# Attention: seven PSUM banks instead of three for the scores of the last 17 steps

## The edit

From the place WIDE on, which is the first score behind the last maxima (pass 30, tile 36), places go round seven banks: 3 to 6 and then the three of the old ring. The first four of these places wait for all maxima to be read; every later one waits until ScalarE has emptied the place seven before it. The transposed shift and the sums use the new numbering too, and readers take their bank from the same function. The instructions and their order on each engine stay.

```diff
@@ -94,6 +94,15 @@
+WIDE = place_score(PASSES - 2, (STEPS - (AHEAD - STEPS)) * STEP_TILES)
+WIDE_BANKS = [3, 4, 5, 6] + [(WIDE + i) % RING_BANKS for i in range(RING_BANKS)]
+
+
+def bank_of(place):
+    return place % RING_BANKS if place < WIDE else WIDE_BANKS[(place - WIDE) % len(WIDE_BANKS)]
...
             def wait_bank(place):
-                if place >= RING_BANKS:
+                if place >= WIDE + 4:
+                    pe.wait_ge(S["exp_done"], place - len(WIDE_BANKS) + 1)
+                elif place >= WIDE:
+                    pe.wait_ge(S["max_free"], 2 * MAX_STEPS)
+                elif place >= RING_BANKS:
                     pe.wait_ge(S["exp_done"], place - RING_BANKS + 1)
...
             def score(n, t):
                 place = place_score(n, t)
                 wait_bank(place)
-                pe.matmul(ps[:, place % RING_BANKS, :], kbuf[(n // 2) % 3][0:ROWS, t * P:(t + 1) * P], qbuf[n % 3][0:ROWS, :],
+                pe.matmul(ps[:, bank_of(place), :], kbuf[(n // 2) % 3][0:ROWS, t * P:(t + 1) * P], qbuf[n % 3][0:ROWS, :],
                           start=True, stop=True).then_inc(S["score_ready"], 1)
...
-                    act.activation(probs[:, u % SLOTS, :], ps[:, place % RING_BANKS, :], ACT.Exp, scale=SCALE)\
+                    act.activation(probs[:, u % SLOTS, :], ps[:, bank_of(place), :], ACT.Exp, scale=SCALE)\
                        .then_inc(S["exp_done"], 1)
```

More of the change, by code:

```diff
@@ L592, in values @@
                 for k in range(key_tiles_of(c)):
-                    last = pe.matmul(ps[:, place % RING_BANKS, k * P:(k + 1) * P],
+                    last = pe.matmul(ps[:, bank_of(place), k * P:(k + 1) * P],
                                      c_T[:, (4 * c + k) * P:(4 * c + k + 1) * P], w_v[:, :], start=True, stop=True)
@@ L600, in turn_shift @@
                 pe.wait_ge(S["split_done"], n + 1)
-                pe.transpose(ps[0:3 * HT, place % RING_BANKS, 0:P], shift_cols[:, :, :].rearrange("p a t -> p (a t)"),
+                pe.transpose(ps[0:3 * HT, bank_of(place), 0:P], shift_cols[:, :, :].rearrange("p a t -> p (a t)"),
                              ident[:, :]).then_inc(S["score_ready"], 1)
@@ L669, in sums @@
                 for t in range(HT):
-                    last = pe.matmul(ps[:, place % RING_BANKS, t * DV:(t + 1) * DV], acc_sb[:, t * P:(t + 1) * P], sel[:, 0:DV],
+                    last = pe.matmul(ps[:, bank_of(place), t * DV:(t + 1) * DV], acc_sb[:, t * P:(t + 1) * P], sel[:, 0:DV],
                                      start=True, stop=True)
@@ L1007, in copy_values @@
                 act.copy(v9[:, 4 * c:4 * c + key_tiles_of(c), :, 0:DH],
-                         ps[:, place % RING_BANKS, 0:w].rearrange("p (t h d) -> p t h d", h=HEADS, d=DH))\
+                         ps[:, bank_of(place), 0:w].rearrange("p (t h d) -> p t h d", h=HEADS, d=DH))\
                    .then_inc(S["exp_done"], 1)
@@ L1015, in copy_shift @@
                 act.wait_ge(S["score_ready"], place + 1)
-                act.copy(shift_rows[:, :], ps[0:3 * HT, place % RING_BANKS, 0:P]).then_inc(S["exp_done"], 1)
+                act.copy(shift_rows[:, :], ps[0:3 * HT, bank_of(place), 0:P]).then_inc(S["exp_done"], 1)
             def copy_acc(n):
@@ L1025, in copy_sums @@
                 act.copy(osum[:, half * HT:(half + 1) * HT, h, :],
-                         ps[:, place % RING_BANKS, 0:HT * DV].rearrange("p (t d) -> p t d", d=DV)).then_inc(S["exp_done"], 1)
+                         ps[:, bank_of(place), 0:HT * DV].rearrange("p (t d) -> p t d", d=DV)).then_inc(S["exp_done"], 1)
             def exponentials(n, s):
```

## The computation

```python
q = split_heads(layernorm(x) @ Wq + bq)          # 16 heads, 1024 x 8
k = split_heads(ctx @ Wk + bk)                   # 16 heads, 6404 x 8
v = split_heads(ctx @ Wv + bv)
logits = einsum('bhqd,bhkd->bhqk', q, k) / sqrt(8) + mask * -1e9
ctx_out = einsum('bhqk,bhkd->bhqd', softmax(logits), v)
x = x + merge_heads(ctx_out) @ Wo + bo
# then: x + mixture of experts, x + second cross-attention, x + second mixture of experts
```

## The kernel as it stood

| what | value |
|---|---|
| time, median of 3 runs | 1862.65 us (1860.94 to 1866.44) |
| the profiled execution | 1861.22 us, span 1859.6 us |
| TensorE, VectorE, ScalarE busy | 1726.4, 1306.0, 1151.0 us |
| chain that ended last, by engine | PE 85%, DVE 5%, issue 4%, ACT 3% |
| scores, line 651 | 1632 matmuls, mean 383 ns |
| exponentials, line 1035 | 1632, mean 602 ns, 299.8 us idle before them |
| weighings, line 658 | 3264 matmuls for 1632 tiles, mean 596 ns |

### Its profile

The page is one execution under the profiler, slowest core; times in us unless marked ns, Lnnn a source line. Parts: engine busy times, 40 slices in busy tenths (PEclk is TensorE's granted clock), DMA queues, the critical chain, the costliest instruction groups (busy, mean ns, idle before and its releaser), DMA issues.

```text
span 1859.6 us, 29208 instructions
## 1 busy us (share of the span) xinstructions
PE 1726.4 (93%) x9718; PEld 718.0 (39%) x9718; DVE 1306.0 (70%) x1784; ACT 1151.0 (62%) x2312; POOL 97.3 (5%) x309
## 2 busy tenths in 40 slices
PE   4899999999999999999999999997899899997595
PEld 2422222322222222222322222222566577776353
DVE  5978888788878888888888888862466555554453
ACT  3477777777777777777777777776344466662131
POOL 1000000000000000000000000000001000000332
PEclk8899999999999999999999999999799899998698
DMA  3131020120210201202112020013011000000385
GB/s 108 31 40 18 7 23 9 18 23 3 25 16 9 23 7 21 23 3 25 14 12 23 4 23 3 3 38 101 16 36 37 1 0 0 0 0 1 91 243 153
DMA packets 55779, 57.08 MB, mean 31 GB/s; under 512 B 12505, under 2 KB 51753, under 8 KB 54057
## 3 DMA queue, kind: packets, MB, share of 16 engines
q1 hardware_dynamic: 47475, 46.85, 13.5%
q0 software_dynamic: 2432, 6.30, 1.2%
q10 hardware_dynamic: 5760, 2.49, 0.5%
HBM read 31.67 MB, written 6.44 MB: 20 GB/s over the span
## 4 chain that ended last, share of the span: by engine, by line
PE 85%; DVE 5%; issue 4%; ACT 3%; DMA 1%; SPq 1%; POOL 0%; ACTq 0%; POOLq 0%; DVEq 0%
PE ps L658 22%; PE ps L651 20%; PE ps L581 18%; PE ps L786 4%; PE ps L805 4%; PE ps L748 3%; PE ps L725 3%; PE ps L794 3%; ACT probs L1035 2%; PE ps L670 1%; PE ps L898 1%; DVE step_max L1238 1%; PE ps L593 1%; PE ps L913 0%; PE ps L532 0%
## 5 line engine op out<-in xcount | busy, mean ns | idle before, releaser
L1238 DVE TENSOR_REDUCE step_max<-ps 128x2 f32<-128x1024 f32 (+1 forms) x832 | 963.4, 1201 | 227.5 <-PE ps L581 227.4
L1035 ACT ACTIVATE probs<-ps 128x512 f32<-128x512 f32 x1632 | 843.8, 602 | 299.8 <-PE ps L651 299.8
L651 PE MATMUL ps<-qbufs,kbufs 78*128 78x512 bf16 x1632 | 502.2, 383 | 7.3 <-ACT probs L1035 5.5
L581 PE MATMUL ps<-kbufs,qbufs 75*128 75x512 bf16 (+1 forms) x1664 | 492.4, 377 | 17.2 <-DVE step_max L1238 10.6
L658 PE MATMUL ps<-probs,v 128*9 128x512 f32 x3264 | 436.0, 596 | 0.0
L651 PEld LDWEIGHTS ps<-qbufs,kbufs 78*128 78x128 bf16 x1632 | 124.1, 96 | 543.6 <-ACT probs L1035 413.2
L581 PEld LDWEIGHTS ps<-kbufs,qbufs 75*128 75x128 bf16 x1664 | 161.7, 98 | 175.8 <-issue 17.5
L1373 DVE COPY probs<-ps 128x512 f32<-128x512 f32 (+1 forms) x104 | 69.8, 671 | 92.0 <-PE ps L794 92.0
L805 PE MATMUL ps<-kbufs,probs 128*128 128x128 f32 (+1 forms) x816 | 109.9, 278 | 0.1
L1088 ACT COPY k_parts<-ps 128x512 f32<-128x512 f32 (+1 forms) x104 | 59.2, 570 | 81.4 <-PE ps L786 80.6
L658 PEld LDWEIGHTS ps<-probs,v 128*9 128x9 f32 x3264 | 49.4, 88 | 154.8 <-ACT probs L1035 128.2
(11 more groups left out here) (217 smaller groups left out, 871.2 us busy)
## 6 DMA issues: line engine op xcount, KB each, us to landing
kbufs<-k_parts SPq DMA_DIRECT2D x45, 306.0 KB
v<-L_ffn_routed_gate_w_dram SPq DMA_DIRECT2D x40, 128.0 KB, 2.9
v<-n_L_ffn_routed_up_w_dram SPq DMA_DIRECT2D x40, 128.0 KB, 3.7
v<-L_ffn_routed_down_w_dram POOLq DMA_DIRECT2D x40, 128.0 KB, 3.8
kbufs<-in_L_ffn_We_dram SPq DMA_DIRECT2D x62, 64.0 KB, 1.9
xs_sorted<-zeros SPq DMA_DIRECT2D x1, 2560.0 KB, 17.4
y_sorted<-kbufs SPq DMA_DIRECT2D x5, 512.0 KB, 4.8
kbufs<-in_ctx_dram SPq DMA_DIRECT2D x2, 1152.0 KB
```

Of the source, the lines that this page charges most:

```text
L581: last = pe.matmul(ps[:, 3 + t, 0:w], qbuf[n % 3][0:ROW_SHIFT, t * P:(t + 1) * P], kbuf[h % 3][0:ROW_SHIFT, s * BANK:s * BANK + w], start= ...
L651: pe.matmul(ps[:, place % RING_BANKS, :], kbuf[(n // 2) % 3][0:ROWS, t * P:(t + 1) * P], qbuf[n % 3][0:ROWS, :], start=True, stop=True).th ...
L1035: act.activation(probs[:, u % SLOTS, :], ps[:, place % RING_BANKS, :], ACT.Exp, scale=SCALE)\
L1238: dve.tensor_reduce(step_max[:, n % 2, 2 * pair:2 * pair + 2, s], ps[:, 3 + 2 * pair:5 + 2 * pair, 0:w], AX.X, ALU.max)\
```

## Forecast, written ahead of the run

A loop between TensorE and ScalarE was taken to bound the last 17 steps: 17 x 0.42 = 7.1 us at best, less some tenths for first score and copies, gives 6.6 us and 1856.0 us, range 1852.5 to 1860.0 us.

## Measured

New time over old: 0.995, so faster.

| | before | after |
|---|---|---|
| time, median of 6 runs | 1861.18 us (1859.84 to 1866.44) | 1852.84 us (1850.47 to 1854.52) |
| the profiled execution | 1861.22 us, span 1859.6 us | 1854.52 us, span 1852.9 us |

The ratio after to before, of the means of the six runs, is 0.995, with a 95% interval of 0.9937 to 0.9963: the kernel became faster by about 0.5%.

A forecast was written before the change was run, and what follows sets the result against it.

The forecast's parts named there:

- The main cause: Last 17 steps: each step's fourth score waits 0.43 us for one of three banks; seven banks remove that wait.
- The sum of the steps: Last 17 steps: each falls by 0.42 us, 17 x 0.42 = 7.1 us at best, wholly on the path.
- the cap: Last 17 steps: the gain is limited to near ScalarE's 6.2 us of waits for scores plus a little.
- the tenths for the copies: Some tenths of a us taken off the gain for the first score's wait and the copies between passes.
- Both engines at their limit: Last 17 steps: TensorE needs 1.94 us a step and ScalarE 1.95 us, so both come out at about 1.95 us.
- The counter-argument: Weighings wait singly for exponentials, losing their 1.04 us side-by-side run; step stays 2.37 us, time 1862 us; within 0.3%: 0.29.

## Review

### Why the prediction was right in its mechanism and short in its size

**The main cause, as predicted.** The gain is the wait of each step's fourth score for one of three banks. It was said that TensorE writes three scores, waits 0.43 us longer than the spacing of the scores until an exponential empties a bank, and so starts the weighings and the next step late. With seven banks the step fell from 2.37 to 1.95 us, and the stretch of the last 17 steps from 42.87 to 35.94 us. With the seven banks used in turn but the old wait of three places kept, the step stayed at 2.37 us and the kernel at 1860.10 us beside 1860.06 us for the kernel before. With one bank more and not four, the step was 1.94 us and the stretch 6.00 us shorter. So it is the wait that was paid for, not the banks' identity, and the fourth bank brings most of it.

**The sum of the steps came out right by errors that cancel.** 17 equal steps at 0.42 us were said to give 7.1 us at best, and the stretch gave 6.93 us. But only twelve steps gained the 0.43 us, 5.17 us together. The two steps of three tiles fit the old ring and had no wait to lose (TensorE's waits for banks before were 15, not 17): one took 1.73 us before and after, and from the last one's scores to the end of the stretch it became 0.11 us longer (2.70 to 2.81 us), since ScalarE's last exponentials ended 2.11 us behind those scores and no longer 2.00 us. The three steps around the change of pass gained 0.69 us with the transposed shift, 0.55 us beside the copy of the weighted sums and 0.79 us with the product that adds up the strips, 2.03 us together: there the old ring made TensorE wait a second time, or for 0.49 us and not 0.26. The first score, which now waits for the last maxima, took 0.16 us back. 5.17 + 2.03 - 0.11 - 0.16 = 6.93 us. That 17 times 0.42 comes near it is luck.

**The step that failed is the size of the gain: the cap and the tenths for the copies.** The forecast came down from 7.1 to 6.6 us for two reasons, and both were mis-sized. ScalarE's waits for scores, 6.2 us, "plus a little" were taken for the most that could be won; the stretch gave 6.93 us. ScalarE's idle time in the stretch fell from 7.14 to 1.80 us, which is 5.34 us; its busy time also fell, from 35.73 to 34.14 us, by 1.59 us, and the two make the 6.93 us. The busy time fell with the same exponentials because each group of four used to end with one whose last part overlapped with nothing: one alone takes about 0.60 us, but 35 in a row took 17.25 us, 0.49 us each. A list of waits does not hold that part. The other reason was some tenths to be lost at the first score and at the copies between the passes. The first score did cost 0.16 us. At the copies the sign was wrong: the three steps there gained 0.74 us more than three plain ones. Of the copies one still costs time with seven banks, 0.12 us: the step beside the copy of the weighted sums took 2.06 us, and with exponentials of half the columns 1.94 us.

**The rest of the gap is not in the changed stretch.** Predicted and measured times are 3.2 us apart, and the gain in the stretch, 6.93 us where 6.6 was forecast, is 0.3 us of it. The forecast started from 1862.65 us, a median of three runs that spread over 5.5 us; six runs gave 1861.18 us and 18 later ones, beside other kernels, 1860.06 us. Beside those 18 the kernel with seven banks is 7.2 us faster, close to the stretch, and by them the start of the sum was 2.6 us too high. That would account for most of the gap, but the 18 runs were not taken together with those of the change, so it is not shown. The difference of 8.3 us between the medians of six runs is 1.4 us more than the stretch shows, and nothing was found in the program for those 1.4 us: the profiled executions before and after differ by 6.7 us in their spans, and from the end of the attention's projection on they are alike to 0.03 us (1859.6 - 1294.74 and 1852.9 - 1288.01 us). In the other kernels the medians missed the stretch in both directions: with four banks the median fell by 5.1 us where the stretch fell by 6.0, with half the exponentials by 8.5 where it fell by 42.87 - 35.34 = 7.5. That points to the scatter of runs; its cause stays open.

**Both engines at their limit: right to about 0.01 us.** It was said that TensorE and ScalarE would both need about 1.95 us a step. TensorE's step is 1.94 to 1.95 us, with 35.82 us busy of 35.94 us. ScalarE runs without a break, and four of its exponentials take (17.25 - 0.60) / 34 x 4 = 1.96 us, the last one's 0.60 us left out. TensorE holds the step here: with exponentials of half the columns ScalarE was idle for 0.73 us a step, and the step stayed at 1.94 us. Whether ScalarE would take over in a longer stretch, once its small lag had filled the seven banks, was not tried.

**The counter-argument did not come true.** The weighings were feared to wait singly for their exponentials and to lose their side-by-side run, with 1862 us. They took 1.05 us as a group, as before (1.04 us). They belong to the step before the scores just written, so their exponentials were done in time; only at the very end, where nothing else is left for TensorE, does the last group come apart, as it did before.

The Trainium skill (Perfetto Trace Analysis, Optimization Strategy) says that one and the same gap repeating on the engine that should be saturated can mean too little SBUF or PSUM for the next tile. The trace agrees: the 0.26 us wait came at nearly every step before, and with one more bank the plain steps fell from 2.37 to 1.94 us. The Trainium skill's advice in the same notes (Perfetto Trace Analysis, Matmuls) to rotate independent matmul groups through different PSUM banks needs the wait beside it here: with seven banks in rotation and the wait left at three, the time did not move.

### What to carry to other kernels

Count the buffers of a ring against the work of one turn of the loop: three banks for a step of four scores made the fourth wait in every such step, and the fourth bank alone brought 6.00 of 6.93 us. Price the turns that differ from the plain one by themselves: a step of three scores gained nothing, a step in which a fifth product went through the ring gained 0.69 or 0.79 us and not 0.43, and only there and behind a copy did more than four banks still help. Price such a change by the step's period before and by what each engine needs for a step without waits, and not by the list of waits, which leaves out the end of each group that overlaps with nothing. For a gain of some tenths of a per cent, take the start of the sum from more than three runs, and read the size from the changed stretch in both traces.

### What had not been expected of the hardware

Runs differ in stages that no edit touched. The start of the last maxima's instruction lay between 1241.7 and 1243.3 us in the five profiled kernels. The loop of the routed experts in the second mixture, by the first and last start of its multiplications on VectorE, took 72.2 us in the kernel before and 70.5 us in the one with the old wait (instructions of one line: count, ns min/median/max, first and last start). In the kernel before:

```profile
L1487 DVE TENSOR_TENSOR probs<-probs,ps x40: 409/410/422, 1765.6 to 1837.8; 128x256 f32<-128x256 f32 x40
```

In the kernel with seven banks and the old wait:

```profile
L1498 DVE TENSOR_TENSOR probs<-probs,ps x40: 408/410/423, 1765.9 to 1836.4; 128x256 f32<-128x256 f32 x40
```

The instructions themselves take 410 ns in both; the loop between them varies by 1.7 us, a quarter of what the change brings.
